# One list of steps, reordered: inputs turned behind the first scores, copies of probabilities ahead of exponentials, variances a stage sooner

### What is the reference?

```python
def _layer(x, wqkv, qs, ksc, wo, lg, lb, w1, b1, w2, b2):
    h = shift_token(x)
    q, k, v = split(h @ wqkv)              # 8 heads of 64
    q, k = rotary_xpos(l2norm(q) * qs, l2norm(k) * ksc)
    o = local_attention(q, k, v)           # own window of 128 and the one before
    x = x + o @ wo
    h = shift_token(x)
    mu, var = h.mean(-1, keepdims=True), h.var(-1, keepdims=True)
    h = (h - mu) / jnp.sqrt(var + 1e-05) * lg + lb
    a, g = jnp.split(h @ w1 + b1, 2, axis=-1)
    return x + (a * gelu(g)) @ w2 + b2
```

### What does the change do?

Only the list of steps changes; no instruction is added or taken away. Ahead of the first attention stage, the last layer norm of the mixer's output, the transposes of queries and keys of window 0 and the turning of input 2 now stand in front of two weight copies of ScalarE (`highW1`). In stages 0 and 1 the input of window s+3 is turned directly behind the first half of the scores. In stages 3 and 4 the first two `pT` stand ahead of the first two exponentials. `var` of window 0 moves to the end of stage 3 and that of window 1 into stage 4, where both `ln` follow; `var` and `ln` of window 2 move up in the tail.

```diff
@@ -1115,8 +1115,8 @@
     steps.extend(("highW1", 0, j) for j in W1_ORDER[0:2])
     steps.extend([("kq", 0, PRE_W), ("mixDown", 0, second[1]), ("mixDown", 0, second[2]), ("mixVar", 0, 1)])
     projected(0, 1, ("qk", "sq", "v"))
+    steps.extend([("mixLn", 0, 1), ("kq", 0, 0), ("xT", 0, 2)])
     steps.extend(("highW1", 0, j) for j in W1_ORDER[2:])
-    steps.extend([("mixLn", 0, 1), ("kq", 0, 0), ("xT", 0, 2)])
     projected(0, 1, ("rotSum", "rotSin"))
     steps.append(("xTlow", 0, 2))
     projected(0, 1, ("rot",))
@@ -1126,10 +1126,16 @@
         for s in range(NW):
             before, ahead = s - 1, s + 2 < NW
             steps.append(("sim", layer, s, 0))
+            if s + 3 < NW:
+                steps.append(("xT", layer, s + 3))
             if s:
                 steps.append(("recip", layer, before))
+            if s + 3 < NW:
+                steps.append(("xTlow", layer, s + 3))
             if ahead:
                 steps.append(("qk", layer, s + 2))
+            first = 0 if ahead else 2
+            steps.extend(("pT", layer, before, u) for u in range(first))
             steps.extend([("exp", layer, s, 0), ("exp", layer, s, 1)])
             if s >= 2:
                 steps.append(("oTlow", layer, s - 2))
@@ -1145,21 +1151,21 @@
                     steps.append(("mlpPart", layer, W1_ORDER[2]))
             elif s == 3:
                 steps.append(("mlpPart", layer, W1_ORDER[3]))
-            elif s == 4 and more:
-                steps.append(("qkvPart", layer + 1, 0))
-            if s == 4:
-                steps.extend([("var", layer, 0), ("ln", layer, 0)])
+            elif s == 4:
+                steps.append(("var", layer, 1))
+                if more:
+                    steps.append(("qkvPart", layer + 1, 0))
             if s:
-                steps.extend(("pT", layer, before, u) for u in range(3))
+                steps.extend(("pT", layer, before, u) for u in range(first, 3))
             steps.append(("sim", layer, s, 1))
             if ahead:
                 projected(layer, s + 2, ("sq",))
-            if s + 3 < NW:
-                projected(layer, s + 3, ("xT", "xTlow"))
             if ahead:
                 projected(layer, s + 2, ROTARY)
             if s:
                 steps.extend([("pv", layer, before, 0), ("pT", layer, before, 3), ("rT", layer, before)])
+            if s == last:
+                steps.extend([("ln", layer, 0), ("ln", layer, 1)])
             if s >= 2:
                 steps.append(("wo", layer, s - 2))
             if s + 1 < NW:
@@ -1171,15 +1177,16 @@
                 steps.append(("v", layer, s + 2))
             if s:
                 steps.append(("oT", layer, before))
+            if s == last - 1:
+                steps.append(("var", layer, 0))
             if s == 0:
                 steps.append(("splitWo", layer))
             if s == 1:
                 steps.append(("splitW2", layer))
-        steps.extend([("var", layer, 1), ("ln", layer, 1)])
         steps.extend([("zT", layer, 0), ("recip", layer, last), ("oTlow", layer, last - 1), ("pT", layer, last, 0), ("pT", layer, last, 1)])
-        steps.extend([("zT", layer, 1), ("pT", layer, last, 2)])
-        steps.extend([("pv", layer, last, 0), ("pT", layer, last, 3), ("rT", layer, last)])
-        steps.extend([("var", layer, 2), ("ln", layer, 2), ("wo", layer, last - 1)])
+        steps.extend([("var", layer, 2), ("zT", layer, 1), ("pT", layer, last, 2)])
+        steps.extend([("pv", layer, last, 0), ("ln", layer, 2), ("pT", layer, last, 3), ("rT", layer, last)])
+        steps.append(("wo", layer, last - 1))
         if more:
             steps.append(("qkvPart", layer + 1, 1))
         steps.append(("zT", layer, 2))
```

### What did one profiled run look like?

The page is one execution under the profiler, slowest core; times in us unless marked ns, Lnnn a source line. Parts: engine busy times, 40 slices in busy tenths (PEclk is TensorE's granted clock), DMA queues, the critical chain, the costliest instruction groups (busy, mean ns, idle before and its releaser), DMA issues.

```text
span 407.2 us, 6355 instructions; the slowest of 8 cores (399.0 to 407.2 us)
## 1 busy us (share of the span) xinstructions
PE 343.5 (84%) x2236; PEld 272.4 (67%) x2236; DVE 284.3 (70%) x648; ACT 214.2 (53%) x516; POOL 110.3 (27%) x96
## 2 busy tenths in 40 slices
PE   0789909999798999978898778999978898779897
PEld 0435707886565768766787668789856787668695
DVE  4769999784732425569997767747899996654824
ACT  0674493212335143277776876345547877884351
POOL 2200000002331105677544010217247751104210
PEclk9999977997679999989999999999989999999999
DMA  6930070400004100300042201200000000000000
GB/s 156 235 108 3 0 204 5 132 25 2 0 0 138 54 0 0 123 0 3 0 156 75 80 7 39 96 2 0 2 0 2 1 4 10 5 11 8 14 28 26
DMA packets 14319, 17.85 MB, mean 44 GB/s; under 512 B 1474, under 2 KB 12716, under 8 KB 14288
## 3 DMA queue, kind: packets, MB, share of 16 engines
q1 hardware_dynamic: 14288, 17.45, 14.3%
HBM read 16.13 MB, written 0.66 MB: 41 GB/s over the span
## 4 chain that ended last, share of the span: by engine, by line
PE 33%; DVE 16%; issue 11%; ACT 7%; POOL 1%; DVEq 0%; ACTq 0%; POOLq 0%
PE d_ps L1468 5%; PE qk_ps L1444 5%; PE a_ps L1444 3%; DVE SM L1850 3%; PE d_ps L1587 3%; PE o_ps L1536 3%; PE a_ps L1475 3%; PE d_ps L1511 2%; DVE HT L1933 2%; ACT SM L1635 2%; PE d_ps L1558 2%; PE a_ps L1453 2%; PE a_ps L1437 2%; PE d_ps L1453 2%; ACT PT L1602 1%
## 5 line engine op out<-in xcount | busy, mean ns | idle before, releaser
L1714 POOL TENSOR_TENSOR Rn<-Ssum,Half 128x16 f32<-128x16 f32 (+1 forms) x11 | 30.7, 2794 | 67.7 <-DVE Ssum L1822 67.7
L1635 ACT ACTIVATE SM<-SM,Nb 128x256 f32<-128x256 f32 (+1 forms) x80 | 38.8, 489 | 14.3 <-DVE Nb L1850 14.2
L1444 PE MATMUL qk_ps<-Wqkv,XT 128*128 128x512 f32 x126 | 34.6, 426 | 2.4 <-DVEq L1840 2.2
L438 PE MATMUL m_a_ps<-m_Comb,SS 128*128 128x256 f32 x96 | 26.3, 440 | 10.3 <-DVE SS L790 10.3
L438 PEld LDWEIGHTS m_a_ps<-m_Comb,SS 128*128 128x128 f32 x96 | 21.3, 226 | 15.0 <-DVE SS L790 10.7
L1850 DVE CUSTOM_DVE_ANT_0 SM<-d_ps,Mk 128x256 f32<-128x256 f32 (+1 forms) x80 | 28.0, 405 | 4.8 <-PE d_ps L1511 4.3
L1444 PEld LDWEIGHTS qk_ps<-Wqkv,XT 128*128 128x128 f32 x126 | 24.7, 201 | 9.2 <-issue 3.2
L743 POOL TENSOR_TENSOR m_Rd<-m_Rd,Half 128x3 f32<-128x3 f32 x2 | 1.7, 856 | 100.0 <-DVE m_Rd L796 100.0
L1724 POOL TENSOR_TENSOR Rd<-Ve,Half 128x1 f32<-128x1 f32 x10 | 5.5, 553 | 83.8 <-DVE Ve L1915 83.8
L1511 PE MATMUL d_ps<-KT,QT 64*128 64x128 f32 x304 | 23.3, 293 | 4.4 <-ACT KT L1602 1.9
L1602 ACT ACTIVATE PT<-a_ps 128x512 f32<-128x512 f32 (+1 forms) x40 | 21.0, 572 | 9.6 <-PE a_ps L1523 9.5
(11 more groups left out here) (220 smaller groups left out, 834.5 us busy)
## 6 DMA issues: line engine op xcount, KB each, us to landing
Stage<-wqkv SPq DMA_DIRECT2D x2, 1536.0 KB, 8.0
W1Stage<-w SPq DMA_DIRECT2D x2, 1364.0 KB, 6.6
Stage<-w SPq DMA_DIRECT2D x2, 640.0 KB
m_X<-x SPq DMA_DIRECT2D x8, 128.0 KB, 3.8
MixerMlp<-state_in SPq DMA_DIRECT2D x1, 1024.0 KB, 10.7
MixerMlp<-state_out_t SPq DMA_DIRECT2D x1, 1024.0 KB, 13.7
MixerMlp<-up_wt SPq DMA_DIRECT2D x1, 1024.0 KB, 7.2
MixerMlp<-down_wt SPq DMA_DIRECT2D x1, 1024.0 KB, 9.6
```

Source lines behind the costliest of these rows:

```text
L438: last = nc.tensor.matmul(bank[:, 0:D], SS[:, k, c, w * P:(w + 1) * P], Comb[:, k, c, :], start=(i == 0), stop=(i == K * NC - 1))
L1444: last = nc.tensor.matmul(bank, lhs[x][c], Wqkv[y][:, c, part * INNER:(part + 1) * INNER], start=(c == 0 and (x, y) == HIGH_LOW[0]), stop= ...
L1635: last = nc.scalar.activation(s, s, ACT.Exp, bias=Nb[:, two(w), 2 * u + i:2 * u + i + 1], scale=-1.0, accum_out=Rs[:, two(w), head:head + 1])
L1714: nc.gpsimd.tensor_tensor(Rn[:, heads(w)], Ssum[:, heads(w)], Half[:, heads(w)], ALU.pow).then_inc(rn_done, 1)
```

### What were the times without the change?

| | |
|---|---|
| profiled execution, time | 409.39 us |
| span of the slowest core (core 2) | 407.2 us |
| spans of the eight cores | 399.0 to 407.2 us |
| TensorE matmul busy | 343.5 us (84%) |
| VectorE busy | 284.3 us (70%) |
| ScalarE busy | 214.2 us (53%) |
| GpSimd busy | 110.3 us (27%) |
| granted TensorE clock, mean of core 2 | 0.958 |

### Faster or slower?

New time over old: 0.9853, so faster.

The ratio of the changed kernel to the kernel before is 0.9853 with a 95% interval of 0.9797 to 0.9909. Against the 408.59 us of before that is 402.6 us, 6.0 us less (3.7 to 8.3 us).

The account below looks back on a forecast made before the run. TensorE is busiest and takes turns with VectorE in setting the end; only waits on the path can fall. 3.2 + 0.6 + 1.1 + 1.3 = 6.2 us off 408.59 gives 402.4 us, range 399 to 406 us.

Parts of the forecast that it names:

- stages 3 and 4: Both layers: ending the waits for copied probabilities, with the layer norm taken out in stage 4, saves 3.2 us.
- the turned inputs: Stages 0 and 1: waits disappear but mostly reappear at the next projection; 0.7 us saved in layer one, 0.6 in two.
- Copies ahead of exponentials: Stages 3 and 4: four waits, 4.9 us, end but save only partly; stage 3 gives 0.6 and 0.3 us.
- Stage 4: Scores to output projection, layer norm taken out in front of it: 1.1 us saved in layer one, 1.2 us in two.
- Keys ahead of the weight copies: Ahead of stage 0: first scores waited 1.9 us for the keys' copy; 1.1 us saved, VectorE's cosine product following closely.
- The tails: Tail of each layer: earlier variances free TensorE, but ScalarE is tight; 0.3 us saved per layer, 0.6 us in all.
- The strongest way to the other side: Input's rest delays scores and third transposes (stages 0, 1), copies delay exponentials (3, 4): 1 to 2 us each, about 410 us.

### Why was the prediction right?

The prediction was 402.4 us, 6.2 us less than before; the kernel measured 402.6 us (ratio 0.9853, 0.9797 to 0.9909). That the sum came so close is partly luck: stages 3 and 4 were forecast at 3.2 us and brought 1.7 us, the turned inputs were forecast at 1.3 us and brought 2.2 us, and the two errors met in the middle. The main cause of the outcome is not the largest wait that the change ends but two early moves: keys of window 0 turned in front of two weight copies, in the first layer, and inputs turned directly behind the first scores, in stages 0 and 1 of both. A kernel with these two moves alone had all of this shortening, 1.32 us ahead of the first scores, 1.51 us over stages 0 to 2 in the first layer and 0.96 us in the second, 3.8 us, of which 0.6 us is TensorE's clock in stage 0. The copies of probabilities and the variances brought 1.7 us in stages 3 and 4. With cores at the lower clock left out of stages 0 to 2 of the first layer and of the tails, the gain from the keys of window 0 to the end is 5.5 us: 2.2 us up to the scores of stage 3 of the first layer, 0.96 us in the same stages of the second, 1.7 us in stages 3 and 4, and 0.6 us in the tails.

**Copies ahead of exponentials: rightly discounted.** The prediction read four waits of TensorE for copied probabilities ahead of the product with V, 4.9 us, and took only a part, since the output projection behind them needs a bank that VectorE must first empty. With the copies alone put back, all four waits of 1.22 us came back and the distances grew by 0.51, 0.00 and 1.28 us and shrank by 0.2 us: 1.6 us; without the moved variances they were worth 0.9 us. Stage 3 was forecast at 0.6 and 0.3 us and gave 0.51 and 0.00. In the second layer VectorE casts a weight for 0.50 us ahead of the masks, which it doesn't in the first, and the output projection waited 1.07 us for the masks there and 0.53 us in the first.

**Stage 4: the step that failed.** The prediction counted 1.1 us in the first layer and 1.2 us in the second from the scores of stage 4 to the output projection, because the layer norm leaves the place in front of VectorE's masks. It measured 0.27 and 0.92 us. What it passed over is that variances take places in front of masks in its stead. In the second layer TensorE's wait of 1.22 us for the copies ends, but the variance of window 0 stands in front of the first masks and delays the second scores by 0.36 us. In the first layer the variance of window 1 adds to that: it needs the half of the window that is shifted by a transfer, started only one stage earlier. VectorE of the changed kernel, first core 3, which is typical in this, then core 2, the slowest:

```profile
219.70 0.29 DVE L1917 BATCH_NORM_STATS2 Bn<-XM 128x6 f32<-128x128 f32 x1 [0.48 <-DMA XS<-XM]
...
222.01 0.42 DVE L1857 CUSTOM_DVE_ANT_0 SM<-d_ps,Mk 128x256 f32<-128x256 f32 x1
...
222.84 1.68 PE L1565 MATMUL d_ps<-Wo,OT 128*128 128x256 f32 x12 [1.44 <-DVE Nb L1857]
```

```profile
214.69 3.91 SPq L1408 DMA_DIRECT2D XS<-XM  x1
...
221.90 0.29 DVE L1917 BATCH_NORM_STATS2 Bn<-XM 128x6 f32<-128x128 f32 x1 [2.33 <-DMA XS<-XM]
...
225.04 1.81 PE L1565 MATMUL d_ps<-Wo,OT 128*128 128x256 f32 x12 [3.28 <-DVE Nb L1857]
```

On core 3 VectorE stands 0.48 us for the transfer and spends 0.9 us on the variance, the masks come late, and the projection waits 1.44 us; on the slowest core VectorE stands 2.33 us and the projection waits 3.28 us. In the second layer the same variance waited for no transfer. With this one variance moved behind the masks the distance from the scores of stage 4 to the projection in the first layer was 6.51 us on all four cores with a mean granted clock over 0.95, against 7.98 us in the median; in the second it stayed 6.25 us. The tail behind it grew by 0.5 us, so the place costs about 1.0 us.

**Turned inputs: undersized.** TensorE turns the input of a window, ScalarE copies it, and VectorE stores the rest. The prediction took 0.7 and 0.6 us of the waits for this, which looked like about 5 us, on the ground that VectorE has the same work either way and the next projection waits for it. Part of that came: the waits of that projection grew from 2.2 to 3.8 us on the slowest core. With only the inputs put back the stretch from the first scores to those of stage 3 took 39.62 in place of 38.41 us, and 37.27 in place of 36.31 us: 1.2 and 0.96 us. VectorE does have the same instructions, but not the same time. From its sum of squares ahead of stage 1 of the second layer to the one in that stage, core 3, it took 11.85 us before:

```profile
296.33 1.21 DVE L1819 TENSOR_REDUCE Ssum<-Sq 128x16 f32<-128x1024 f32 x1
...
308.18 1.21 DVE L1819 TENSOR_REDUCE Ssum<-Sq 128x16 f32<-128x1024 f32 x1
```

and 11.28 us after:

```profile
295.01 1.21 DVE L1826 TENSOR_REDUCE Ssum<-Sq 128x16 f32<-128x1024 f32 x1
...
306.29 1.21 DVE L1826 TENSOR_REDUCE Ssum<-Sq 128x16 f32<-128x1024 f32 x1
```

The 0.57 us are the input's rest. GpSimd's product and VectorE in this stretch, before:

```profile
303.25 1.97 POOL L1721 TENSOR_TENSOR QKr<-QKr,Rn 128x1024 f32<-128x1024 f32 x1
```

```profile
303.38 2.92 DVE L1861 TENSOR_TENSOR Wo<-Stage,Wo 128x1024 fp32r<-128x1024 f32 x1
...
307.60 0.41 DVE L1806 TENSOR_TENSOR XT<-a_ps,XT 128x256 fp32r<-128x256 f32 x1
```

and after:

```profile
301.94 1.97 POOL L1728 TENSOR_TENSOR QKr<-QKr,Rn 128x1024 f32<-128x1024 f32 x1
```

```profile
302.07 0.41 DVE L1813 TENSOR_TENSOR XT<-a_ps,XT 128x256 fp32r<-128x256 f32 x1
...
302.65 2.34 DVE L1868 TENSOR_TENSOR Wo<-Stage,Wo 128x1024 fp32r<-128x1024 f32 x1
```

In both the split of the weights (Wo) ends 1.08 us after GpSimd's product (306.30 - 305.22 and 304.99 - 303.91), whenever it was started, as if it stood until that is done. The input's rest, 0.41 us and two casts of a column, runs beside GpSimd. Put ahead of the split it fills time in which VectorE would stand; behind the masks it took time of its own. The Trainium skill (SBUF — State Buffer, "SBUF: two separate sides") says that a VectorE operation with two SBUF inputs and a GpSimd operation that reads SBUF exclude each other for a whole instruction. The trace agrees: the split reads two SBUF tiles and ends behind the product both times, and the rest, which reads one SBUF tile and one of PSUM, runs beside it.

This is one stage. The same distance one stage earlier fell by 0.41 us (13.57 to 13.16 us), and 0.30 us of that is a wait of VectorE for ScalarE's copy of the input, which is gone. The two stages make up the 0.96 us of that layer.

**Keys ahead of the weight copies: right.** Forecast 1.1 us, because VectorE's cosine product follows closely; measured 1.32 us ahead of the first scores (3.24 to 1.92), in every kernel that has this move. With the inputs in their old place 0.3 us of it were lost again in stage 0, so about 1.0 us is the keys' own.

**The tails: about as forecast, and covered by the clock.** Forecast 0.3 us each. On cores at full clock they took 17.4 us before in both layers, and after it 17.3 us (one core) and 16.97 us. That TensorE's wait of 1.77 us for the normalised window would turn into one for ScalarE was right: it is 1.77 us again, for ScalarE's copies. The medians of the profiled execution, 0.72 us longer and 1.55 us shorter, are set by how many cores fell to the lower clock there: 4 before and 7 after in the first tail, 6 and 2 in the second.

**The strongest way to the other side**, 1 to 2 us each time from pushing back the second scores and third transposes in stages 0 and 1 and the exponentials in 3 and 4, did not come as a loss: stages 0 to 2 and stage 3 are shorter or as long. Stage 2 did become longer, 14.8 in place of 14.1 us and 14.6 in place of 13.7 us, and was 14.1 and 13.7 us again with the inputs put back. That is taken off in the 1.51 and 0.96 us; how much of it is delayed work was not separated. The 0.36 us at the second scores of stage 4 come from the variance and not from the copies: they were there with the copies put back, and gone with the variances put back.

### What carries over to other kernels?

A wait on the busiest engine is worth what the next shared buffer lets through: look up who must empty the bank that the following group needs, and when, before adding up waits. When work is moved to an earlier place on an engine that works in order, ask what that work itself waits for, transfers above all, since everything behind it waits along. And where VectorE and GpSimd alternate, the place of an operation decides whether it fills a blocked stretch or lengthens the chain.

### What did the runs show of the hardware?

The granted clock of TensorE fell on some cores and not on others in the same stretch of the same kernel. The second tail of the changed kernel from the projection of stage 4 to the next one, on core 3 and on core 2 (columns: stretch, its length, busy us of PE, PEld, DVE, ACT, POOL with instructions, granted clock, DMA share, GB/s), and the product with V within it on core 2:

```profile
340.36:348.98 8.62, 6.77 (x72) 5.71 (x70) 5.16 (x17) 7.94 (x23) 0.53 (x1) 1.00 0.03 10
```

```profile
342.66:352.85 10.19, 8.34 (x71) 7.08 (x70) 5.77 (x19) 8.14 (x23) 0.70 (x1) 0.83 0.03 8
```

```profile
349.44 1.98 PE L1543 MATMUL o_ps<-PT,V 128*64 128x128 f32 x16
```

The product took 1.09 us on core 3. The clock has two levels, 2.4 and 1.2 GHz; the 0.83 is the mean of a stretch that has both. Behind a wait of 1.77 us core 2 fell to the lower one, which costs 1.6 us, and core 3 had the same wait and did not. Before the change this was so in 10 of 16 tails (8 cores, 2 layers), after it in 9, so the change doesn't show in their number. In stage 0 of the first layer it does: before, 6 of 8 cores had 0.73 to 0.84 there, and core 0's projection took 5.43 us where core 7's at full clock took 3.04 us; after, all eight had 1.00, and with the inputs put back 2 of 8 had 0.86. Ahead of that stage TensorE waited 1.9 us for the keys before and 0.6 us after. That the shorter waits for keys and inputs keep the clock up there fits these counts of one profiled execution each, and was not tried by itself; the lower clock made 0.6 us of the median before (39.9 against 39.3 us).

The two small transfers of a window's shifted half are issued by SyncE. In the first layer the second one took 0.95 us to issue for window 0 and 3.91 us for window 1 on the slowest core (1.04 and 2.08 us on core 3). During the latter weights of the next layer were being loaded, at 245 GB/s in the mean of 214 to 219 us. That the load delays it was not tried.
